# Causal mask of the scores added in PSUM by TensorE, a head's row maxima by two plain VectorE reductions

### Which function is being tuned?

```python
x = x + attention(layernorm(x), ctx, ctx)     # per head, below
scores = einsum('bhqd,bhkd->bhqk', q, k) * SCALE
scores = where(causal, scores, NEG)
attn = softmax(scores, axis=-1)
out = einsum('bhqk,bhkd->bhqd', attn, v)      # then heads joined, @ Wo.T
x = x + ffn(layernorm(x))                     # gelu(x @ W1[expert] + b1) @ Wo + bo + x, layer norm
```

### Which lines change?

The mask now has two triangular blocks of 128 columns. TensorE adds it to the diagonal blocks of the scores by three matmuls with the identity (128, 256 and 128 columns). VectorE reads bank 0 (512 columns, one row of queries) in one plain maximum reduction, and banks 1 and 2 (six pieces of 128 columns) in a second one; each frees its banks. Once per group of four heads two small reductions join the pieces (3 of them, and 2). The sums in PSUM are no longer written back by VectorE.

```diff
-        mask = sb("mask", [P, SQ], bf16)
+        mask = sb("mask", [P, 2, P], bf16)
...
-                for k, tiles in enumerate(((3,), (2, 0), (1,))):
-                    dve.wait_ge(s_fill, 3 * n + k + 1)
-                    for qt in tiles:
-                        c = S_COL[qt]
-                        scores = ps[:, S0 + c // 512, c % 512:c % 512 + S_LEN[qt]]
-                        last = nc.vector.tensor_tensor_reduce(
-                            out=scores, in0=scores, in1=mask[:, SQ - S_LEN[qt]:SQ], scale=1.0, scalar=NEG,
-                            op0=ALU.add, op1=ALU.max, accum_out=mmax[:, g % 2, qt, j:j + 1])
-                    last.then_inc(s_free, 1)
+                own_max = mmax[:, g % 2, j, :]
+                dve.wait_ge(s_fill, 2 * n + 1)
+                nc.vector.tensor_reduce(own_max[:, 0:1], ps[:, S0, :], mybir.AxisListType.X, ALU.max
+                                        ).then_inc(s_free, 1)
+                dve.wait_ge(s_fill, 2 * n + 2)
+                blocks = ps[:, S0 + 1:S0 + 3, :].rearrange("p a b -> p (a b)")[:, 0:PCOLS - SQ]
+                nc.vector.tensor_reduce(own_max[:, 1:1 + (PCOLS - SQ) // P], blocks.rearrange("p (s k) -> p s k", k=P),
+                                        mybir.AxisListType.X, ALU.max).then_inc(s_free, 1)
                 if j == GH - 1:
+                    four = mmax[:, g % 2, :, :]
+                    dve.wait_ge(s_free, 2 * n + 2)
+                    nc.vector.tensor_reduce(four[:, :, 2 * MSTEP], four[:, :, 1:4], mybir.AxisListType.X, ALU.max)
+                    nc.vector.tensor_reduce(four[:, :, 3 * MSTEP], four[:, :, 5:7], mybir.AxisListType.X, ALU.max
+                                            ).then_inc(m_join, 1)
...
-                for k, tiles in enumerate(((3,), (2, 0), (1,))):
-                    if n >= 1:
-                        pe.wait_ge(s_free, 3 * (n - 1) + k + 1)
-                    for qt in tiles:
-                        c = S_COL[qt]
-                        last = nc.tensor.matmul(ps[:, S0 + c // 512, c % 512:c % 512 + S_LEN[qt]],
-                                                aug[0:KROWS, g % SLOTS, 0, h, qt * P:(qt + 1) * P],
-                                                aug[0:KROWS, g % SLOTS, 1, h, 0:S_LEN[qt]], start=True, stop=True)
-                    last.then_inc(s_fill, 1)
+                def block(qt, start):
+                    c = S_COL[qt]
+                    return nc.tensor.matmul(ps[:, S0 + c // 512, c % 512:c % 512 + S_LEN[qt]],
+                                            aug[0:KROWS, g % SLOTS, 0, h, qt * P:(qt + 1) * P],
+                                            aug[0:KROWS, g % SLOTS, 1, h, 0:S_LEN[qt]], start=start, stop=False,
+                                            skip_group_check=True)
+
+                def cover(bank, c, k):
+                    return nc.tensor.matmul(ps[:, S0 + bank, c:c + k * P], identb[:],
+                                            mask[:, 0:k, :].rearrange("p a b -> p (a b)"), start=False, stop=True,
+                                            skip_group_check=True)
+
+                if n >= 1:
+                    pe.wait_ge(s_free, 2 * (n - 1) + 1)
+                block(3, True)
+                cover(0, S_LEN[3] - P, 1).then_inc(s_fill, 1)
+                if n >= 1:
+                    pe.wait_ge(s_free, 2 * (n - 1) + 2)
+                block(2, True)
+                block(0, False)
+                cover(1, S_LEN[2] - P, 2)
+                block(1, True)
+                cover(2, S_LEN[1] - P, 1).then_inc(s_fill, 1)
...
+            pe.wait_ge(consts, 6)
             for n in range(LAG):
                 scores(n)
```

More of the change, by code:

```diff
@@ L147, in cross_attention_moe_ffn @@
         mhalf = sb("mhalf", [P, 1])
-        mmax = sb("mmax", [P, 2, QT, GH])
+        MSTEP, MFINAL = 4, (3, 0, 2, 1)
+        mmax = sb("mmax", [P, 2, GH, MSTEP * QT])
         mparts = sb("mparts", [P, 2, QT, 2, GH], bf16)
@@ L193, in cross_attention_moe_ffn @@
         s_free = sem("s_free")
+        m_join = sem("m_join")
         m_high = sem("m_high")
@@ L457, in _ @@
             pool.wait_ge(pool_own, own)
-            nc.gpsimd.affine_select(out=mask[:, SQ - P:SQ], in_=mask[:, SQ - P:SQ], compare_op=ALU.is_ge, fill=NEG,
-                                    base=0, pattern=[[-1, P]], channel_multiplier=1).then_inc(consts, 1)
+            nc.gpsimd.affine_select(out=mask[:], in_=mask[:], compare_op=ALU.is_ge, fill=NEG, base=0,
+                                    pattern=[[0, 2], [-1, P]], channel_multiplier=1).then_inc(consts, 1)
             nc.gpsimd.affine_select(out=identb[:], in_=ones_sq[:], compare_op=ALU.is_equal, fill=0.0, base=0,
@@ L714, in _ @@
                 remainder(job)
-            dve.wait_ge(consts, 5)
             def head_max(n):
                 g, j = n // GH, n % GH
-                for k, tiles in enumerate(((3,), (2, 0), (1,))):
-                    dve.wait_ge(s_fill, 3 * n + k + 1)
-                    for qt in tiles:
-                        c = S_COL[qt]
-                        scores = ps[:, S0 + c // 512, c % 512:c % 512 + S_LEN[qt]]
-                        last = nc.vector.tensor_tensor_reduce(
-                            out=scores, in0=scores, in1=mask[:, SQ - S_LEN[qt]:SQ], scale=1.0, scalar=NEG,
-                            op0=ALU.add, op1=ALU.max, accum_out=mmax[:, g % 2, qt, j:j + 1])
-                    last.then_inc(s_free, 1)
-                if j == GH - 1:
+                own_max = mmax[:, g % 2, j, :]
@@ new lines, in head_max @@
+                if j == GH - 1:
+                    four = mmax[:, g % 2, :, :]
[3 more added lines that the diff above has]
+                                            ).then_inc(m_join, 1)
+                    finals = four.rearrange("p h (q s) -> p q h s", s=MSTEP)[:, :, :, 0]
@@ L731, in head_max @@
                     if g >= 2:
                         dve.wait_ge(misc_fill, MISC_AT[("mT", g - 2)] + 1)
-                    dve.wait_ge(s_free, 3 * n + 3)
-                    nc.vector.tensor_scalar(mparts[:, g % 2, :, 0, :], mmax[:, g % 2, :, :], -1.0, None,
+                    dve.wait_ge(m_join, g + 1)
+                    nc.vector.tensor_scalar(mparts[:, g % 2, :, 0, :], finals, -1.0, None,
                                             ALU.mult).then_inc(m_high, 1)
                     dve.wait_ge(m_high, g + 1)
-                    nc.vector.scalar_tensor_tensor(out=mparts[:, g % 2, :, 1, :], in0=mmax[:, g % 2, :, :],
+                    nc.vector.scalar_tensor_tensor(out=mparts[:, g % 2, :, 1, :], in0=finals,
@@ L1021, in misc @@
                 if MISC_BANK[i] < T0:
-                    pe.wait_ge(s_free, 3 * NH)
+                    pe.wait_ge(s_free, 2 * NH)
                 before = [m for m in MISC[:i] if MISC_BANK[MISC_AT[m]] == MISC_BANK[i]]
@@ L1032, in misc @@
                         last = nc.tensor.transpose(bank[0:2 * GH, qt * P // 2:(qt + 1) * P // 2].bitcast(bf16),
-                                                   mparts[:, k % 2, qt, :, :].rearrange("p a b -> p (a b)"),
+                                                   mparts[:, k % 2, MFINAL.index(qt), :, :].rearrange("p a b -> p (a b)"),
                                                    identb[:])
```

### What did one profiled run look like?

One profiled execution on the slowest core, in us unless ns is written; L12 is line 12 of the kernel. 1 busy time (PEld: TensorE's weight loads), 2 busy tenths in 40 slices (PEclk: granted clock), 3 DMA queues, 4 the chain that ended last, 5 costly groups with the idle time before them and its releaser, 6 DMA issues.

```text
span 284.9 us, 4080 instructions
## 1 busy us (share of the span) xinstructions
PE 242.0 (85%) x1465; PEld 167.5 (59%) x1465; DVE 170.0 (60%) x453; ACT 91.8 (32%) x152; POOL 97.9 (34%) x113
## 2 busy tenths in 40 slices
PE   0969995997999879997995995599999999999950
PEld 0434472543444435544684973488888888888950
DVE  3471986787699978699588409815641111116655
ACT  1244531664757544774441112022022020000100
POOL 4653571000003027618047008369733030002222
PEclk9997998698999999999999599999999999999995
DMA  6736698169344002020010000011022200000102
GB/s 163 247 102 190 195 198 207 59 195 219 73 112 111 4 1 77 0 77 0 2 48 25 0 0 2 0 40 33 23 60 74 71 0 0 3 0 14 40 22 74
DMA packets 24252, 19.67 MB, mean 69 GB/s; under 512 B 2016, under 2 KB 23616, under 8 KB 24232
## 3 DMA queue, kind: packets, MB, share of 16 engines
q1 hardware_dynamic: 24056, 19.01, 24.2%
q0 software_dynamic: 176, 0.40, 0.8%
HBM read 15.11 MB, written 4.19 MB: 68 GB/s over the span
## 4 chain that ended last, share of the span: by engine, by line
PE 56%; DVE 25%; DMA 5%; issue 4%; SPq 3%; POOL 3%; ACT 3%; POOLq 0%; DVEq 0%; ACTq 0%
PE ps L1105 28%; PE ps L1137 8%; DVE ps L726 5%; PE ps L957 4%; DMA aug<-mrow 4%; PE ps L1010 3%; PE ps L971 3%; DVE xmT1h L826 2%; DVE xn L687 2%; PE ps L988 2%; PE ps L1053 2%; POOL rstd L442 2%; DVE xmT0h L826 2%; DVE xmT1l L826 2%; DVE xmT0l L826 1%
## 5 line engine op out<-in xcount | busy, mean ns | idle before, releaser
L726 DVE CUSTOM_DVE_ANT_0 ps<-ps,mask 128x512 f32<-128x512 f32 (+3 forms) x128 | 58.6, 524 | 10.9 <-PE ps L971 10.8
L861 DVE CAST g_h<-g_ring 128x512 fp32r<-128x512 f32 (+1 forms) x17 | 12.4, 728 | 56.8 <-ACT g_ring L654 56.8
L988 PE MATMUL ps<-aug 98*128 98x512 bf16 (+3 forms) x128 | 31.0, 319 | 5.1 <-DMA aug<-mrow 4.2
L654 ACT ACTIVATE g_ring<-ps 128x512 f32<-128x512 f32 (+1 forms) x17 | 9.8, 575 | 77.4 <-PE ps L1105 77.4
L1105 PE MATMUL ps<-xmT1h,w1h 128*128 128x512 f32 (+1 forms) x72 | 26.7, 371 | 6.2 <-DVE xmT1l L826 4.8
L630 ACT ACTIVATE pT<-ps 128x512 f32<-128x512 f32 x32 | 19.2, 599 | 39.2 <-PE ps L994 39.2
L971 PE MATMUL ps<-aug 96*128 96x512 bf16 (+3 forms) x128 | 28.2, 313 | 2.9 <-DVE mmax L726 2.9
L501 POOL TENSOR_TENSOR w1l<-w1f,w1h 128x1024 fp32r<-128x1024 f32 x8 | 19.5, 2441 | 31.9 <-ACT w1h L603 31.9
L524 POOL TENSOR_TENSOR oq<-oq,rsum 128x256 f32<-128x256 f32 x7 | 5.2, 743 | 64.0 <-DVE rsum L749 64.0
L1105 PE MATMUL ps<-xmT0h,w1h 128*128 128x512 f32 x64 | 25.7, 401 | 1.6 <-DVE xmT0l L826 1.6
L1105 PE MATMUL ps<-xmT1l,w1h 128*128 128x512 f32 (+1 forms) x72 | 26.4, 366 | 0.0
(11 more groups left out here) (114 smaller groups left out, 485.7 us busy)
## 6 DMA issues: line engine op xcount, KB each, us to landing
w1f<-in_w SPq DMA_DIRECT2D x32, 128.0 KB, 2.3
parts_scratch<-split SPq DMA_DIRECT2D x24, 128.0 KB
aug<-parts_scratch SPq DMA_DIRECT2D x16, 192.0 KB, 3.2
aug<-parts_scratch SPq DMA_DIRECT2D x16, 128.0 KB, 3.4
xs<-in_x SPq DMA_DIRECT2D x2, 512.0 KB, 6.1
ctxT_s<-in_ctxT SPq DMA_DIRECT2D x2, 512.0 KB, 8.9
aug<-parts_scratch SPq DMA_DIRECT2D x16, 64.0 KB, 3.6
wo_s<-in_wo SPq DMA_DIRECT2D x1, 1024.0 KB, 6.3
```

The lines of the kernel that those rows point to most:

```text
L726: last = nc.vector.tensor_tensor_reduce(out=scores, in0=scores, in1=mask[:, SQ - S_LEN[qt]:SQ], scale=1.0, scalar=NEG, op0=ALU.add, op1=AL ...
L861: nc.vector.tensor_copy(g_h[:, i % 2, cols], g_ring[:, i % 2, cols]).then_inc(gh_done, 1)
L988: nc.tensor.matmul(ps[:, T0 + c // 512, c % 512:c % 512 + T_LEN[kt]], aug[0:KROWS_M, g % SLOTS, 1, h, kt * P:(kt + 1) * P], aug[0:KROWS_M, ...
```

### How fast was the old version?

| | |
|---|---|
| median of 3 runs | 287.59 us (284.73 to 287.93) |
| profiled execution: its time, its span | 286.59 us, 284.9 us |
| busy over the span: TensorE, VectorE | 242.0 us (85%), 170.0 us (60%) |
| row maxima on VectorE (L726), 32 heads | 58.6 us |
| score blocks on TensorE (L971), 32 heads | 28.2 us |
| share of L726 in the chain that ended last | 5% |
| share of L971 in that chain | 3% |

### What was expected?

VectorE and TensorE limit each other in attention, then TensorE alone; its added 8 us, less 3 to 4, some 2 and about 1, leaves 1: 287.6 + 1 = 288.6 us, between 283.5 and 292.5 us in 8 of 10 cases.

### Did it help?

Slower: a run takes 0.74% more time than it did.

The kernel with the change takes 286.92 us (median of 20 runs, 284.29 to 291.41) beside 286.63 us for the kernel before (20 runs, 283.9 to 289.91). The ratio is 1.0074 (95% interval 1.0038 to 1.011). The ratio compares only runs within 1.5% of each kernel's own fastest run, so it need not be the ratio of the medians and hangs on that one run. The means of all 20 runs of each are 287.04 and 286.89 us: 0.2 us apart, with a 95% interval of -1.0 to +1.4 us. The profiled execution took 287.09 us, its span is 285.3 us; before they were 286.59 and 284.9 us.

What follows compares the result with a forecast made beforehand.

Steps and rivals of the forecast that it cites:

- The price of each part: Attention, per head: two plain reductions save VectorE about 0.3 us; three added matmuls cost TensorE 0.22, nearer 0.25 us.
- TensorE has little real slack: Attention scores: weight loads stood 14.4 us for VectorE's maxima, the matmuls only 2.9 us, so TensorE has little to give back.
- TensorE becomes the limit: Attention: VectorE frees up and TensorE limits; of its added 8 us, 3 to 4 come back from waits in the steady part.
- About 1 us comes back in the opening: Opening, where TensorE waits for the first heads: about 1 us of its added 8 us comes back.
- some 2 us fall where the path waits on transfers: Where the path waits on transfers of maxima: some 2 us of TensorE's added 8 us fall there.
- The strongest way to the other side: Attention: weight-load waits are truthful, VectorE's 0.3 us a head shortens most of 32 steps, about 280 us; over 2% faster: 0.15.

Runs made afterwards that it cites:

- waits filled: Two reductions without mask matmuls, except heads 5, 6, 7, 9, 10, 11 with theirs four times each, against the kernel before: 282.31 beside 285.58 us, ratio 0.9924.

### Why was the prediction right in the time and wrong in the parts?

The forecast was 288.6 us, 1 us or 0.35% over the kernel before, most likely no change beyond 2%. None beyond 2% was measured: the ratio is 1.0074 (1.0038 to 1.011), in a repeat 1.0114 (1.0043 to 1.0184), while the means of all runs lie 0.2 us apart (-1.0 to +1.4) and in the repeat 1.1 us (-0.7 to +3.0).

The main cause of so small a move is a trade between the two engines of the attention part. Two stretches of the profile that repeat to 0.1 us show it: the opening, from the first head's row maximum to the copy of the first four heads' maxima, and the steady groups, three groups of four heads between about 79 and 114.5 us. With the two reductions alone, without TensorE's mask matmuls, the steady groups took 33.96 us where the kernel before took 35.65; with the mask matmuls, as the change has them, 34.71 us. In the opening the reductions bring 0.36 us and the matmuls cost 0.73. Together the two stretches gain 0.57 us, 0.2% of the kernel.

That the total came near is in good part luck. The steady groups, which the forecast's sum leaves with a loss, gained 0.94 us, and the opening, where it expected 1 us back, lost 0.37 us; and the sum starts from 287.6 us, the median of three runs, which twenty runs put at 286.63.

- **The price of each part was right.** VectorE was to save about 0.3 us a head and TensorE to pay about 0.25. The maxima of a head went from 1.90 to 1.55 us, the score part on TensorE from 0.56 to 0.79 us. The saving lies in starts and accumulator reads, not in columns: the custom instruction took 0.70 us for 512 columns and 0.33 for 128, 0.96 ns a column, the reduction 0.69 us for 512 and 0.95 for 768, 1.02 ns a column. The Trainium skill, in VectorE: DVE Perf Modes, section The perf-mode tier table, gives `tensor_reduce` one rate only, and calls it the slowest operation in its Rules for kernel authors. The trace has it at one type and place only, fp32 from PSUM, so it can't show other rates; there it was within a tenth of the custom form by the column. What of the steady groups' gain is due to the shorter time, and what to two hand-overs of banks instead of three or to sums no longer written back, no run separates.
- **"TensorE has little real slack" was wrong.** This step was read from matmuls that are modelled as busy for 9.54 us of 10 and waited only 2.9 us in all. Added to the kernel before, 12 heads' mask matmuls, 12 x 0.23 = 2.8 us, lengthened the steady groups by 0.35 us only. So the slack was there, and the weight-load waits were the truthful ones: those for VectorE's maxima between 76 and 115 us were 7.7 us before, 3.1 us with the mask matmuls added alone and 2.2 us with the change. The Trainium skill has a related warning in Trainium Kernel Development and Optimization, section Performance Expectations: matmul busy time "is a bad metric for how close a kernel is to roofline, because matmuls are pipelined"; it names the share of the peak reached (MFU) and the busy share of LDWEIGHTS, the weight loads, as the good ones. The trace agrees: between 80 and 90 us, with matmuls busy for 9.54 us of 10, weight loads were busy for 4.49.
- **"TensorE becomes the limit", with a loss in the steady part, was wrong in sign.** TensorE is the busier engine after the change, and between 76 and 115 us VectorE waits 4.3 us for it, before 1.3 us. But the steady groups became 0.94 us shorter. Doubling the mask matmuls cost 1.43 us there and not 2.8, so TensorE alone does not set the pace even then.
- **"About 1 us comes back in the opening" was wrong in sign.** The first seven heads are interleaved with projections that keep TensorE busy: 13.38 us of 14 between 28 and 42 us before, 13.91 after. What VectorE saves there frees little, and what TensorE is given is paid: +0.37 us, by the reductions -0.36 and by the matmuls +0.73. With the matmuls left out of the first seven heads alone the opening took 11.56 us and the ratio was 0.9999 (0.9954 to 1.0044).
- **The clock was not in the prediction, and it moves more than the change does.** The granted clock is TensorE's, as a share of 2.4 GHz; its low level is 0.50. TensorE waits twice for transfers of maxima, near 48 and 68 us. In the four profiled executions with the longest idle time ahead of the first transfer (1.34 to 2.46 us, the kernels before and after among them) the clock fell to its low level after it; with 0.83 us, 0.29 us or none it stayed full. The middle stretch, between the opening and the steady groups, took 37.0 to 39.3 us in those four and 34.4 to 35.6 us in the others, so the step "some 2 us fall where the path waits on transfers" was right in direction but lacked this cause: with the mask matmuls alone or twice the two stretches grew by 1.4 and 2.4 us over the kernel before, the middle shrank by 2.8 and 3.4 us, and the ratios were 0.9994 and 0.9996.
- **What the clock is worth.** Over 31 runs of the kernel before, time and mean clock go together with a correlation of -0.92, 1.9 us for 0.01 of clock by a straight fit; a correlation alone shows no cause. By this estimate the reductions alone, whose mean clock was 0.941 beside 0.946, give back 1.0 us of the 2.0 us that their two stretches gain; they measured a ratio of 1.0015 (0.9977 to 1.0052), by the means of all runs 0.7 us less than before (-2.0 to +0.5). With the same reductions and mask matmuls only in the six heads ahead of the two waits, four times each, the mean clock was 0.9555 (before: 0.9496), worth 1.1 us, and the kernel took 282.31 beside 285.58 us, ratio 0.9924 (0.9879 to 0.997).

What stays open is whether the change is faster or slower at all. By the two stretches it should gain 0.57 us; the ratios say some 2 and 3 us slower, and the means of all runs allow either. If it is slower, the loss lies outside the two stretches, where one and the same kernel varies by more: the changed kernel's middle stretch took 38.01 us in one profiled execution and 37.04 in the other, and what follows the steady groups took 170.3 to 172.5 us in the eight profiled executions. At the low clock the change may be dearer: its score part with the masks took 1.39 us from the first matmul's start to the last one's at the low clock (49.46 to 50.85 us) and 0.73 at the full one (52.72 to 53.45); no run isolates this.

The strongest way to the other side, that weight-load waits are truthful and the reductions shorten most steps, to about 280 us, was right in its mechanism and too large: the reductions alone gave 1.69 us over 12 heads, 0.14 us a head and not 0.3, where a head's maxima became 0.35 us shorter; the rest went into VectorE's waits for TensorE, 4.0 us between 76 and 115 us where there were 1.3.

### What carries over to other kernels?

Where two engines hand each other work at nearly equal load, moving work from one to the other returns only the difference; price it by running each half alone and comparing marks in the trace, which here repeat to 0.1 us at the same clock while whole runs spread by 7 us. Read an engine's slack from what its weight loads wait for, not from pipelined matmuls that look busy. Before judging a kernel by its time, look at the granted clock of each stretch: work put on TensorE ahead of a wait that it has anyway can be free or better, the same work in a stretch that TensorE fills is paid.

### What did the runs show of the hardware?

- TensorE's granted clock fell after idle time at a transfer, and with the waits filled by more work ahead of it it did not. Idle time ahead of the first transfer and granted clock of 50 to 62 us: 2.46 us and 0.79 (before), 2.08 and 0.75 (reductions alone), 1.34 and 0.91, 1.39 and 0.87 (the change, twice), 0.83 and 1.00 (no masks in the opening), 0.29 and 1.00 (waits filled). A matmul of 512 columns is modelled at 0.61 us at the low level (1.2 GHz) and 0.38 to 0.39 at the full one (2.4 GHz). In the kernel before, the engine was idle up to 48.45 us, the clock then fell, and it rose again at 55 us while the engine was busy:

```profile
47.00:48.00 1.00, 0.00 (x0) 0.00 (x0) 0.79 (x6) 0.00 (x0) 0.00 (x0) 1.00 1.05 237
49.00:50.00 1.00, 1.00 (x9) 0.77 (x8) 0.00 (x0) 0.60 (x1) 0.00 (x0) 0.50 0.56 137
54.00:55.00 1.00, 1.00 (x6) 0.53 (x5) 1.00 (x5) 0.04 (x1) 0.00 (x0) 0.51 0.00 0
55.00:56.00 1.00, 1.00 (x11) 0.77 (x10) 0.92 (x6) 1.00 (x2) 0.00 (x0) 1.00 0.02 6
```

  The Trainium skill, in TensorE: Matmul & The Clock Gate, Part 1: The HAM clock gate, says that "the default state is throttled, and activity releases the throttle"; the rise under work in these rows agrees, and that the low level is the default no run here shows.
- At the second transfer idle time nearly orders the runs, too: the clock fell after 3.27, 2.67, 2.57, 1.76 and 1.71 us and stayed full after 1.21 and 0.96 us, but also after 1.85 us. The stretch of 70 to 76 us alone misses such a fall where the wait ends early: with no mask matmuls in the opening the clock was 0.50 from 66 to 68 us and 1.00 from 70 to 76.
- With the mask matmuls twice ten runs lay between 283.62 and 286.58 us, with the change twenty between 284.29 and 291.41. More work on TensorE does not by itself make the time steadier: with the mask matmuls added to the kernel before, ten runs lay between 283.95 and 291.41 us.
